# Layer norms of a two-layer transformer kernel spread over single blocks and attention steps

## The edit

- First norm of layer 0 and norm before attention of layer 1: only block 0 is turned before the first projections, block 1 behind the query projections, and later blocks around and inside attention steps (`X0`, `X1` in `build_at`: block 3 in step 6 of layer 0, blocks 2 and 3 in steps 3 and 7 of layer 1). Loads and splits are ordered to match.
- Norms behind attention: statistics, square roots and rows of blocks 0 to 2 are taken in steps 11 to 15, these blocks are turned in the two last steps, and block 3 behind the attention, between the first product of the feed-forward unit and the router's products.
- The weights of the first unit are loaded once the last keys, queries and values are made, and split in step 13 and behind the turned scores of step 15.
- The routing's pieces on VectorE run between half steps of the shared unit. The second round's row scatters of layer 0 follow the gathers of the first two tiles' weights, which came before the first round.
- Buffers moved: the mask's staging tile, `O_W` first among the attention weights, banks of the turned rows, four semaphores for tile weights.

```diff
+            if m % 2:
+                return ((4, 5), (2, 3), (4, 5), (6, 5))[n][k]
+            if n < 2 + (m == 0):
+                return 6 + k if m or n == 2 else 2 * n + k
+            return 4 + k
...
-        def build_at(b):
-
-            early = {0: (1, K0, K1), 1: (1, Q0, Q1), 2: (1, V0, V1)}
-            if b in early:
-                return early[b]
-            n, s = divmod(b, BLK)
-            if s == 3 and n + 2 < NBLK:
-                return n + 2, K0, V0
-            if s == 0 and n + 1 < NBLK:
-                return n + 1, K1, V1
-            if s == 1 and n + 1 < NBLK:
-                return n + 1, Q0, Q1
-            return None
+        K0, K1, Q0, Q1, V0, V1, X0, X1 = "k0", "k1", "q0", "q1", "v0", "v1", "x0", "x1"
+
+        def build_at(l, b):
+
+            if b < 3:
+                return (1,) + ((K0, K1), (Q0, Q1), (V0, V1))[b]
+            m, s = (b + 1) // BLK + 1, (b + 1) % BLK
+            if l == 0:
+                if b == 6:
+                    return 3, X0, X1
+                return (m,) + ((K0, V0), (K1, V1), (Q0, Q1))[s] if m < NBLK and s < 3 else None
+            return (m,) + ((X0, X1), (K0, K1), (Q0, Q1), (V0, V1))[s] if m < NBLK else None
...
+                sp.wait_ge(a["vps"], 2 * NBLK)
+                sp.wait_ge(a["proj"], 4 * NBLK)
...
                 pool.wait_ge(LN["ln_xn"], 2 * B)
 
                 nc.gpsimd.tensor_copy(xn_all[:, :, D], sort_c[:, NSORT:NSORT + B]).then_inc(TS["tlabel"], 1)
                 for r in range(2):
                     if r:
+                        for j in range(2):
+                            for h in range(2):
+                                tile_weights(j, h)
                         pool.wait_ge(TS["scatter"], 16 * B)
...
+                    if b in (1, 3, 5, 10):
+                        add_bias(2 * l, (1, 3, 5, 10).index(b), bo_row[l], a)
+                    if l == 0 and b == 11:
                         split_routers()
-                pool.wait_ge(a["xadd"], B)
-                for par in range(2):
-                    split_unit(f, 0, par, 768 * JT[l])
+                    if b == 13:
+                        pool.wait_ge(a["turn"], 12)
+                        split_unit(f, 0, 0, 768 * JT[l])
+                pool.wait_ge(a["turn"], B)
+                split_unit(f, 0, 1, 768 * JT[l])
...
+                        if made and made[1] == X0:
+                            high(2 * l, made[0])
+                        if l == 0 and b == 4:
+                            normal(0, 3)
+                        if l == 1 and b in (1, 4):
+                            deviation(2, 2 + b // 4)
+                        if l == 1 and b in (2, 6):
+                            normal(2, 2 + b // 4)
+                        if b in ((2, 5), (2, 6))[l]:
                             context_high(2 + b // 4)
+                        if b == 12:
+                            deviation(2 * l + 1, 0)
+                            deviation(2 * l + 1, 1)
+                        if b in (13, 14):
+                            if l == 0:
+                                act.wait_ge(s_vset, 3)
+                            normal(2 * l + 1, b - 13)
+                        if b == 15:
+                            deviation(2 * l + 1, 2)
+                        if b == B:
+                            high(2 * l + 1, 0)
...
+                            normal(2 * l + 1, 2)
+                            high(2 * l + 1, 1)
...
+                high(2 * l + 1, 2)
+                router_copy(l, 0)
+                router_copy(l, 1)
+                deviation(2 * l + 1, NBLK - 1)
+                normal(2 * l + 1, NBLK - 1)
+                router_copy(l, 2)
+                high(2 * l + 1, NBLK - 1)
+                router_copy(l, 3)
...
+                def between(ls, j):
+
+                    if l == 0 and ls == 0 and j == 1:
...
+                def next_statistics(n):
+                    dve.wait_ge(a["xadd"], BLK * (n + 1))
+                    statistics(2 * l + 1, n)
+
                 def attend():
-                    lowest(0)
                     for b in range(B + 2):
...
+                        if build_at(l, b) and made is None:
+                            low(2 * l, build_at(l, b)[0])
+                        if l == 1 and b in (0, 2):
+                            tiles_back(2 + b // 2)
+                            statistics(2, 2 + b // 2)
+                        if l == 0 and b == 11:
+                            first_constants()
+                        if b == 11:
+                            next_statistics(0)
+                            next_statistics(1)
+                        if b == 14:
+                            next_statistics(2)
+                        if b == B:
+                            low(2 * l + 1, 0)
+                            low(2 * l + 1, 1)
...
+                next_statistics(NBLK - 1)
+                low(2 * l + 1, 2)
+                scales(2 * l + 1, NBLK - 1)
+                low(2 * l + 1, NBLK - 1)
...
+                            for k in range(KT):
+                                rows_turned(2 * l + 1, 0, k)
+                        if b == B + 1:
+                            pe.wait_ge(s_wsplit[l], 2)
+                            router_products(0)
+                            for k in range(KT):
+                                rows_turned(2 * l + 1, 2, k)
+                            router_products(1)
...
+                    for k in range(KT):
+                        rows_turned(0, 0, k)
+                    pe.wait_ge(a["aw_lo"], 2)
+                    for item in (K0, K1, Q0, Q1):
+                        unit(0, item)
+                    for k in range(KT):
+                        rows_turned(0, 1, k)
...
+                attend()
+                pe.wait_ge(a["xadd"], B)
+                router_turn(0)
+                router_turn(1)
                 up(l, f, J, 0, 0, True)
+                router_products(2)
+                for k in range(KT):
+                    rows_turned(2 * l + 1, NBLK - 1, k)
+                router_turn(2)
+                router_products(3)
+                router_turn(3)
```

More of the change, by code:

```diff
@@ L246, in _, with load_x @@
         def _(sp):
-            for n in range(NBLK):
+            def load_x(n):
                 sp.dma_start(xres[:, BLK * n:BLK * (n + 1), :],
                              x[BLK * n:BLK * (n + 1)].rearrange("b s d -> s b d")).then_inc(s_x[n], 16)
-                if n == 0:
-                    sp.dma_start(ident[:], ident_in).then_inc(s_ident, 16)
+            load_x(0)
+            sp.dma_start(ident[:], ident_in).then_inc(s_ident, 16)
             sp.dma_start(ctx_raw[:], ctxT[:, :, 0:N]).then_inc(AT[0]["ctx_in"], 16)
@@ L284, in _ @@
                     sp.dma_start(aw_raw[:, i % 2, :], aw[l][:, W_FROM[l][w], :]).then_inc(a[f"aw_in{i % 2}"], 16)
[L285 to L290, removed]
+                if l == 1:
+                    for q in range(2):
+                        sp.wait_ge(TS[f"y_out{q}"], 32 * ((TILES + 1 - q) // 2))
+                    for n in range(NBLK):
+                        src = summed[1 + N * n:1 + N * (n + 1), :].rearrange("(b s) d -> s b d", s=S)
+                        sp.dma_start(xn_all[:, BLK * n:BLK * (n + 1), 0:D], src).then_inc(s_x[n], 16)
                 if l == 0:
@@ L426, in sorting @@
                     if j < TILES:
-                        for h in range(2):
+                        for h in range(2 if j > 1 else 0):
                             tile_weights(j, h)
@@ L494, in _ @@
         def _(act):
[L495 to L527, removed]
@@ new lines, in deviation, with normal @@
+            def deviation(m, n):
+                act.wait_ge(LN["ln_var"], 4 * (NBLK * m + n) + 4)
+                nc.scalar.activation(std[:, n, :], meanvar[:, n, :, 1], ACT.Sqrt,
+                                     bias=eps_col[:]).then_inc(LN["ln_std"], 1)
+            def normal(m, n):
+                act.wait_ge(LN["ln_rstd"], 2 * (NBLK * m + n) + 2)
+                for t in range(BLK):
+                    dst = xn_all[:, BLK * n + t, 0:D] if m == 1 else xn[:, n % 2, t, :]
+                    nc.scalar.activation(dst, xres[:, BLK * n + t, :], ACT.Identity, bias=shift[:, n, t:t + 1],
+                                         scale=rstd[:, n, t:t + 1]).then_inc(LN["ln_xn"], 1)
@@ new lines, in high, with router_copy @@
+            def high(m, n):
+                for k in range(KT):
+                    act.wait_ge(LN["ln_T"], 2 * (NBLK * m + n) + k + 1)
+                    nc.scalar.activation(xT_hi[:, k, N * n:N * (n + 1)], bank[ln_bank(m, n, k)][:],
+                                         ACT.Copy).then_inc(LN["ln_hi"], 1)
+            def router_copy(l, n):
+                rows = slice(0, 2 * NE[l])
+                act.wait_ge(RT["rprod"], NBLK * l + n + 1)
+                if n >= 2:
+                    act.wait_ge(RT["rturn"], NBLK * l + n - 1)
```

(154 more changed lines are left out.)

180 lines of the change are left out of this document (64 added, 116 removed).

## The computation

```python
x = x + xattn0(layernorm(x), ctx, ctx)          # rotary q and k, softmax
x = x + ffn0(layernorm(x))                      # 8 experts, best 2 per token, plus a shared one
x = x + xattn1(layernorm(x), ctx, mask)         # key padding mask, softmax
x = x + ffn1(layernorm(x))                      # 16 experts in 4 groups, best 4, plus shared

def layernorm(x):                               # no scale, no shift
    return (x - mean(x)) / sqrt(var(x) + 1e-5)
```

## The kernel as it stood

| | us |
|---|---|
| median of three executions | 1056.1 |
| the three | 1053.9, 1056.1, 1190.3 |
| the profiled execution's own time | 1050.6 |
| its span in the profile | 1048.8 |
| TensorE busy, of the span | 910.7 |
| VectorE, ScalarE, GpSimd busy | 671.4, 471.4, 321.3 |

### Profiler output for the unedited kernel

How to read it: one execution, slowest core, us unless ns; L and a number is a source line. 1 busy time by engine, 2 the same in 40 slices (tenths; PEclk the granted TensorE clock), 3 DMA queues, 4 the chain that set the end, 5 groups by cost and what they waited for, 6 DMA issues and landing times.

```text
span 1048.8 us, 21972 instructions
## 1 busy us (share of the span) xinstructions
PE 910.7 (87%) x8517; PEld 801.9 (76%) x8517; DVE 671.4 (64%) x1398; ACT 471.4 (45%) x790; POOL 321.3 (31%) x262
## 2 busy tenths in 40 slices
PE   2689888579959999999845999986999999999997
PEld 2578677448859999999834788764778888888886
DVE  5756565477636777777654445546876666666666
ACT  6234445544317777666544554547222222322322
POOL 2321330223745676766421003002112121212210
PEclk9889999889979999999965999997999999999998
DMA  4406600102246888988550000002000000001002
GB/s 138 118 2 186 169 2 2 67 1 86 81 146 182 231 239 231 239 230 236 117 150 21 2 22 2 2 2 61 15 16 19 26 30 15 30 15 30 15 0 81
DMA packets 46115, 85.48 MB, mean 82 GB/s; under 512 B 6240, under 2 KB 33120, under 8 KB 45920
## 3 DMA queue, kind: packets, MB, share of 16 engines
q0 software_dynamic: 14784, 46.44, 16.5%
q1 hardware_dynamic: 31264, 38.09, 12.3%
HBM read 63.73 MB, written 20.79 MB: 81 GB/s over the span
## 4 chain that ended last, share of the span: by engine, by line
PE 66%; DVE 13%; ACT 10%; issue 6%; POOL 3%; DMA 2%; DVEq 0%; POOLq 0%; ACTq 0%
PE bank L1180 36%; PE bank L1216 9%; PE bank L1275 5%; PE bank L1373 3%; PE bank L1379 3%; PE bank L1346 3%; POOL sorted_x L400 2%; ACT prob L635 2%; ACT xn L515 2%; PE bank L1412 2%; PE bank L1422 2%; DMA w_raw<-in_fw,w_idx 1%; DVE qk L1020 1%; DVE rope_b L1020 1%; DVE shift L755 1%
## 5 line engine op out<-in xcount | busy, mean ns | idle before, releaser
L357 POOL TENSOR_TENSOR w_hi<-w_raw,zero_col 128x768 fp32r<-128x768 f32 (+1 forms) x20 | 31.9, 1597 | 357.0 <-PE bank L1216 234.8
L1180 PE MATMUL bank<-xT_hi,w_hi 128*128 128x512 f32 x352 | 139.1, 395 | 2.2 <-DVE hid L958 2.2
L1180 PE MATMUL bank<-xT_lo,w_hi 128*128 128x512 f32 x352 | 139.0, 395 | 0.0
L1180 PE MATMUL bank<-xT_hi,w_lo 128*128 128x512 f32 x352 | 138.8, 394 | 0.0
L945 DVE SCALAR_TENSOR_TENSOR xres<-bank,gate,xres 128x256 f32<-128x256 f32 x320 | 132.7, 475 | 1.2 <-PE bank L1216 1.2
L958 DVE TENSOR_TENSOR hid<-bank,act_sb 128x512 f32<-128x512 f32 x88 | 60.8, 691 | 105.7 <-ACT act_sb L584 105.4
L584 ACT ACTIVATE act_sb<-bank 128x512 f32<-128x512 f32 x88 | 52.6, 598 | 165.9 <-PE bank L1180 165.9
L1180 PE MATMUL bank<-xsT_hi,w_hi 128*128 128x256 f32 x368 | 106.9, 290 | 2.0 <-DVE xsT_lo L912 1.5
L1216 PE MATMUL bank<-w_hi,hid_hi 128*128 128x256 f32 x352 | 100.3, 285 | 6.2 <-DVE hid_lo L966 6.1
L1180 PE MATMUL bank<-xsT_lo,w_hi 128*128 128x256 f32 x368 | 103.8, 282 | 0.0
L1180 PE MATMUL bank<-xsT_hi,w_lo 128*128 128x256 f32 x368 | 103.8, 282 | 0.0
(11 more groups left out here) (199 smaller groups left out, 2277.9 us busy)
## 6 DMA issues: line engine op xcount, KB each, us to landing
w_raw<-in_fw SPq DMA_DIRECT2D x18, 384.0 KB, 3.0
sorted_x<-empty_row SPq DMA_DIRECT2D x2, 2967.0 KB, 20.1
xs<-sorted_x SPq DMA_DIRECT2D x23, 258.0 KB
ctx_raw<-in_ctxT SPq DMA_DIRECT2D x8, 512.0 KB, 4.5
summed<-empty_row SPq DMA_DIRECT2D x1, 2304.0 KB, 26.8
xres<-in_x SPq DMA_DIRECT2D x4, 512.0 KB, 5.9
aw_raw<-in_aw SPq DMA_DIRECT2D x8, 256.0 KB, 5.2
xn_all<-summed SPq DMA_DIRECT2D x4, 512.0 KB, 5.5
```

The lines of the kernel that those rows point to most:

```text
L1180: last = nc.tensor.matmul(dst, lh, rh, start=(i == 0), stop=(i == len(pairs) - 1))
```

## Forecast, written ahead of the run

In the changed stretches a chain, not an engine, was taken to bound the kernel, TensorE mostly waiting for normalised rows. Gains of 52 us less costs of 13 gave net 39 off 1056: 1017 us, 8 in 10 between 1000 and 1040.

## Measured

Faster: a run takes 1.5% less time than it did.

The changed kernel took 1038.3 us (median of four, 1037.1 to 1040.9) against 1055.0: a ratio of 0.985, 95% interval 0.982 to 0.988, 16.7 us less. Of the four executions of the kernel before one took 1190.3 us, in a slower state; the other three have a median of 1053.9, which makes the gain 15.5 us. The profiled execution of the changed kernel spans 1036.7 us against 1048.8, and 12.1 us is the difference that the two traces can explain.

The account below looks back on a forecast made before the run.

Parts of the forecast that it names:

- the gains outside attention: Start, norms behind both attentions, layer 1's prologue and the wait for sorted rows were together to save 52 us.
- the cost side: Table loads, VectorE operations held by GpSimd and more transposes in attention steps were to cost 13 us.
- worst case: Added work all falls on the step chain, 35 us; start and sorting give nothing: 1055 us; 0.13 within 2%, 0.03 slower.
- Held VectorE operations: In attention's last steps, VectorE operations slowed beside GpSimd's split of the first unit's weights were to cost 3 us.
- Table loads: Square roots alternating with exponentials inside attention: about twelve loads of 1.28 us, half on the chain, costing 8 us.
- More turned rows: Two more steps of layer 1 and one of layer 0 carry transposes, costing 2 us.
- Start: First projection, at 27.57 us, needs one block instead of four and begins near 17; 8 us remain as gain.
- Norm and router behind the first attention: Norm stage after layer 0's attention: TensorE's idle 13.1 us saved and a quicker clock, 14 us gained.
- Prologue of layer 1: Before layer 1's attention, half of TensorE's 23.7 us of idle time was to go, 12 us gained.
- the end of layer 1: Norm after the second attention: TensorE's idle 9.3 us and the clock, 10 us gained.
- Places and scatters: Places in half steps and scatters ahead of the weights shorten the 9.7 us wait for sorted rows, 8 us gained.

## Looking back

### Why the prediction was wrong

The forecast was 1017 us, 39 below the kernel before, with most of its chances on a gain of over 2%; measured were 1038.3, 16.7 below, 1.5%. The direction was right, and the gains outside attention came to 42.6 us for the 52 forecast. The step that failed is the cost side: 13 us for everything that moves into attention's steps, of which 3 for VectorE operations held by GpSimd, 8 for table loads, 2 for more turned rows, and nothing for the statistics and the mask's conversion that VectorE does there. The two attentions lengthened by 30.5 us (15.6 and 14.9, by the traces). The time still fell within the stated range, 1000 to 1040, at its slow end. The forecast's own worst case had 35 us of cost, nearer to the 30.5, but nothing for the start and the sorting, which gave 5.8 and 4.7.

- **Main cause, shown.** Attention is a chain of small steps. At the end of step 11 of layer 0 the change puts a mask conversion and the statistics of two blocks, 6.9 us of VectorE, ahead of the small subtraction that the next step's scores wait for; the subtraction had its input at 164.3 us and started at 170.9. TensorE idled 6.35 us and then ran at its lower clock level (granted clock 0.50, sixteen matmuls 2.09 us for 1.15). With the same conversion and statistics cut into pieces and put where VectorE idles anyway, the kernel took 1024.1 us: 14.2 of the 21.3 us between forecast and measurement came back, with no work removed. With only the conversion spread it took 1031.3, so taken out in this order conversion and statistics cost 7.1 each. The forecast priced work by its amount and had no term for its place. The Trainium skill, "TensorE: Matmul & The Clock Gate", section "Architectural detail: the array is 16× 32×32, not 1× 128×128", calls ScalarE's and VectorE's queues strict first-in first-out. The trace agrees.
- **Held VectorE operations, 3 us.** The mechanism was right, and it struck elsewhere. The conversion took 3.56 us beside GpSimd's weight split and 1.22 in the kernel before; with the split moved to the end of attention it took 1.22 again, and a shift of 128x4 there took 2.02 (the forecast calls such a shift one of 16 elements; its row has 4 in each of 128 partitions). That run took 1037.6 us, no gain. In the changed kernel the conversion ended 1.08 us after the split did. The Trainium skill, "SBUF — State Buffer", section "SBUF: two separate sides", describes an exclusive lock on a port pair that GpSimd and certain VectorE operations share, held for the whole instruction. The trace agrees: the conversion runs 1.22 us alone, about what it ran behind the split.
- **Table loads, 8 us.** Eight were added, not twelve; with the variance copied where attention's steps take square roots the kernel took 1032.7 us, so they cost 5.6. The forecast took half of their time to lie on the chain, and that held (5.6 of 10.3).
- **More turned rows, 2 us.** Layer 0's step 6, the one that turns a block there, went from 8.9 to 11.3 us; layer 1's two such steps also changed what else they make, and tell nothing apart.
- **The rest of the steps' loss** is in part open. With the norms behind attention put back behind it and the mask's conversion spread, the steps still took 3.5 us more in layer 0 and 9.4 in layer 1 than before the change, so the early blocks, and what little else stayed in the steps, brought 12.9 of the 30.5 us, as much as the whole cost side of the forecast. Layer 1's steps 0 to 10 lengthened by 8.9 us, 4.1 of which went with two pairs of table loads when the roots were left out. Step 2 of layer 1 went from 9.4 to 13.0. At its end stand the adding of the summed rows (1.21 us) and the statistics (1.7) of block 3, again ahead of the subtraction; no run moved them, so that they are its cause is argued from these rows of the changed kernel:

```profile
584.25 1.21 DVE L969 TENSOR_TENSOR xres<-xn_all,xres 128x1024 f32<-128x1024 f32 x1
...
585.49 1.40 DVE L784 BATCH_NORM_STATS2 stats<-xres 128x6 f32<-128x256 f32 x4
...
587.09 0.39 DVE L1102 TENSOR_TENSOR oT_lo<-bank,oT_hi 128x256 fp32r<-128x256 f32 x1
...
587.59 1.15 PE L1457 MATMUL bank<-q_half,k_full 32*128 32x256 f32 x16 [2.52 <-issue]
```

- **Start, 8 us: 5.8.** The first projection did move from 27.6 to 15.3 us, but other products, roots and splits in between took half back.
- **Norm and router behind the first attention, 14: 9.0.** The forecast put TensorE's 46.1 us of idle time in three norm stages mostly down to waits for normalised rows, 34.0 us in all; 15.0 of those lie in the first norm, at the start, and in the three stages such waits come to 24.7. From step 15 to the logits 38.1 us became 29.1. The last block's norm remains a serial chain there.
- **Prologue of layer 1, 12: 15.4**, and the end of layer 1, 10: 7.7. Both within 3.4 us of the forecast.
- **Places and scatters, 8: 4.7.** From the logits to the first row scatter 28.7 us became 21.4. Half of that is that the first tile's two gathers of weights no longer go first (from the weights' index to the first scatter 5.1 us became 1.4), half that the places were worked out sooner (23.6 us became 20.0). Four gathers, those of the second tile too, then stood ahead of the second round for 5.2 us, and scatters to the tile's row load went from 49.0 to 52.4. TensorE's wait for tile labels fell by 7.7 us, but 4.7 of that is only that the shared unit ended later (301.5 for 296.8), with a new 5.7 us wait for the experts picked for each token. Starting the unit earlier bought little: with its first product behind the router again the way from step 15 to the first tile's rows was 0.9 us longer, though the unit started some 9 us later, and the kernel took 1041.0 us, 2.7 more.

All norm work behind attention put back behind it gave 1032.7 us. So as written the late part, half of the change, cost 5.6 us, and the gain came from the early blocks and the rest; which of the early blocks, half steps and early weight loads gives how much was not tried apart, and stands on the traces' cuts alone.

### What to carry to other kernels

When work is moved off a serial stage into a pipelined loop, price the place before the amount: find, for each engine, the operation that the next step waits for and the idle slot before it, cut the moved work to the slot's length (here pieces of at most 1.7 us in slots of about 3), and never let it stand between a late input and that operation. Here place alone was worth 14.2 us, nearly as much as the whole change. An earlier start of a stage is worth only what the chain behind it can use: ask when the last input of the next serial chain is ready, here the router's logits, and not when the engine gets busy.

### What the runs showed of the hardware

- A float32 to bf16 conversion of 128x2048 took 3.56 us beside a GpSimd tensor operation and 1.22 with none beside it, and moving the GpSimd operation moved the delay to another VectorE operation (a shift of 128x4, 2.02 us for 0.16). Not every VectorE operation is held: statistics of four 128x256 inputs took 1.39 us beside such a split, in the kernel with the mask alone spread, and 1.39 with none beside them in the changed kernel. The conversion in the kernel before:

```profile
42.46 1.22 DVE L972 TENSOR_SCALAR mask_b<-xn 128x2048 bf16<-128x2048 f32 x1
```

- A switch of ScalarE's function cost 1.28 us and nothing visible beside it. Step 12 of the changed kernel:

```profile
178.40 0.29 ACT L637 ACTIVATE low_row<-bank 128x128 f32<-128x128 f32 x1
178.70 1.28 ACT L510 ACT_TABLE_LOAD   x1
179.99 0.48 ACT L510 ACTIVATE std<-meanvar,eps_col 128x4 f32<-128x4 f32 x2
180.38 0.36 ACT L650 ACTIVATE oT_hi<-bank 128x256 fp32r<-128x256 f32 x1
180.76 1.28 ACT L641 ACT_TABLE_LOAD   x1
```

The Trainium skill, "ScalarE: Activation LUTs", section "What ACT_TABLE_LOAD costs", states 1283 ns for the load, as here, and another 1380 for a drain. In these rows gaps of 0.01 us stand before and behind the load, and the measurement decides.

- The lower clock level (granted clock 0.50) came behind the idle stretch of 6.35 us (sixteen matmuls 2.09 us), and not behind one of 2.66 us in the kernel with the conversion spread (granted clock 1.00, 1.15 us); the next step took 9.9 us in the one and 7.8 in the other, with the same two table loads. With the weight split moved behind attention the stretch was 4.00 us, and the level fell within the sixteen matmuls behind it (1.40 us). The last idle stretch alone does not tell it: in the kernel with all spread step 11 itself began at the lower level behind a stretch of 2.01 us, and with the conversion alone spread at the upper one behind the same 2.01.
